# Experts' rows added into the output in DRAM by accumulating scatters

## The diff under test

The output itself takes the place of `answers`. In each of the mixing's four chunks, once the mixing's result has been added, SyncE stores the residual rows to the output. The destination number is now the token's number for both choices. The scatters carry an addition, so that DRAM's row is read, added to and written; each expert's scatters wait for the completion of those of the expert before, since two experts may hold the same token. The buffer of answers, its fills with zeros, its loads, the additions on VectorE and the stores at the end are gone.

```diff
 class MoeInputs:
-        self.empty, self.zero = sb("empty", [P, SLOTS // P, ROW]), sb("zero", [P, TILES * P])
+        self.empty = sb("empty", [P, SLOTS // P, ROW])
...
-        self.answers = nc.dram_tensor("mo_answers", [2 * TOKENS, P], F32).ap()
...
-        g.memset(self.zero[:, :], 0.0).then_inc(self.blank_ready, 1)
...
     def clear(self, sp):
-        sp.wait_ge(self.blank_ready, 3)
+        sp.wait_ge(self.blank_ready, 2)
...
-        for k in range(2):
-            sp.dma_start(self.answers[k * TOKENS:(k + 1) * TOKENS, :].rearrange("(p a) d -> p (a d)", p=P),
-                         self.zero[:, :]).then_inc(self.zeroed, 16)
+    def store(self, sp, out, x_res, c):
+
+        sp.dma_start(out[c * CW:(c + 1) * CW, :].rearrange("(a p) d -> p a d", p=P),
+                     x_res[:, c * CW:(c + 1) * CW].rearrange("p (a d) -> p a d", a=TPC)).then_inc(self.stored, 16)
...
 mid_phase, @block.sync
             load_next(sp)
+            for c in range(CHUNKS):
+                sp.wait_ge(xw_added, c + 1)
+                moe.store(sp, out, x_res, c)
...
 mid_phase, choose(c)
-                link(v.scalar_tensor_tensor(rows[:, c * TPC:(c + 1) * TPC, P + EXPERTS:ROW], full(hot[1]), float(TOKENS),
-                                            every(tokens[:, c * TPC:(c + 1) * TPC]), ALU.mult, ALU.add))
+                link(v.tensor_copy(rows[:, c * TPC:(c + 1) * TPC, P + EXPERTS:ROW], every(tokens[:, c * TPC:(c + 1) * TPC])))
...
 moe_phase, @block.sync
-            for i in range(2):
-                sp.wait_ge(ye_out[i], 16 * 3 * (EXPERTS // 2))
-            for c in range(CHUNKS):
-                for k in range(2):
-                    at = k * TOKENS + c * CW
-                    sp.dma_start(got[:, k, c * TPC:(c + 1) * TPC, :],
-                                 answers[at:at + CW, :].rearrange("(a p) d -> p a d", p=P)).then_inc(got_loaded[c], 16)
...
 moe_phase, @block.gpsimd
-            pool.wait_ge(zeroed, 32)
+            pool.wait_ge(stored, 16 * CHUNKS)
             for e in range(EXPERTS):
                 pool.wait_ge(ye_ready, e + 1)
+
+                if e:
+                    pool.wait_ge(ye_out[(e - 1) % 2], 16 * 3 * ((e - 1) // 2 + 1))
                 for n, (_, r) in enumerate(SLOT_TILES):
-                    g.indirect_dma_start(answers, bass.IndirectOffsetOnAxis(to[0:r, 3 * e + n:3 * e + n + 1], 0), ye[e % 2][0:r, n, :],
-                                         None, bounds_check=2 * TOKENS - 1, oob_is_err=False).then_inc(ye_out[e % 2], 16)
+                    g.indirect_dma_start(out, bass.IndirectOffsetOnAxis(to[0:r, 3 * e + n:3 * e + n + 1], 0), ye[e % 2][0:r, n, :],
+                                         None, bounds_check=TOKENS - 1, oob_is_err=False, compute_op=ALU.add).then_inc(ye_out[e % 2], 16)
+            for i in range(2):
+                pool.wait_ge(ye_out[i], 16 * 3 * (EXPERTS // 2))
...
 moe_phase, @block.scalar
-            for c in range(CHUNKS):
-                act.wait_ge(y_ready, c + 1)
-                act.dma_start(out_tiles[:, c * TPC:(c + 1) * TPC, :],
-                              x_res[:, c * CW:(c + 1) * CW].rearrange("p (a d) -> p a d", a=TPC)).then_inc(stored, 16)
-            act.wait_ge(stored, 16 * CHUNKS)
...
 moe_phase, @block.vector
-            for c in range(CHUNKS):
-                dve.wait_ge(got_loaded[c], 32)
-                x = x_res[:, c * CW:(c + 1) * CW]
-                for k in range(2):
-                    last = v.tensor_tensor(x, x, got[:, k, c * TPC:(c + 1) * TPC, :].rearrange("p a d -> p (a d)"), ALU.add)
...
```

More of the change, by code:

```diff
@@ L899, in __init__ @@
         self.w2 = [sb(f"w2_{i}", [P, KB, P]) for i in range(2)]
-        self.empty, self.zero = sb("empty", [P, SLOTS // P, ROW]), sb("zero", [P, TILES * P])
+        self.empty = sb("empty", [P, SLOTS // P, ROW])
         self.slots = nc.dram_tensor("mo_slots", [SLOTS, ROW], F32).ap()
-        self.answers = nc.dram_tensor("mo_answers", [2 * TOKENS, P], F32).ap()
-        self.blank_ready, self.emptied, self.zeroed = (
-            ctx.enter_context(nc.semaphore("mo_" + n)) for n in ("blank_ready", "emptied", "zeroed"))
+        self.blank_ready, self.emptied, self.stored = (
+            ctx.enter_context(nc.semaphore("mo_" + n)) for n in ("blank_ready", "emptied", "stored"))
         self.consts_loaded, *self.w1_loaded = (ctx.enter_context(nc.semaphore(n)) for n in ("mo_consts", "mo_w1_0", "mo_w1_1"))
@@ L1113, in __init__, with mid_phase @@
         self.scattered = ctx.enter_context(nc.semaphore("ro_scattered"))
-def mid_phase(nc, ahead, wkv, moe, state, x_res, sem_of, load_next):
+def mid_phase(nc, ahead, wkv, moe, state, x_res, out, sem_of, load_next):
     with ExitStack() as ctx:
@@ L1600, in _, with moe_phase @@
             place(LAST)
-def moe_phase(nc, inputs, state, a, out, x_res, sem_of):
+def moe_phase(nc, inputs, state, a, out, sem_of):
     with ExitStack() as ctx:
@@ L1616, in moe_phase @@
         sem = sem_of("mo")
-        slots, answers, emptied, zeroed = inputs.slots, inputs.answers, inputs.emptied, inputs.zeroed
+        slots, stored = inputs.slots, inputs.stored
         SPP = SLOTS // P
@@ L1626, in moe_phase @@
         ye = [sb(f"ye{i}", [P, 3, P]) for i in range(2)]
-        got = sb("got", [P, 2, TILES, P])
         slot_banks = bank("slots0"), bank("slots1")
@@ L1638, in moe_phase @@
         ye_out = [sem(f"ye_out{i}") for i in range(2)]
-        got_loaded = [sem(f"got_loaded{c}") for c in range(CHUNKS)]
-        half_added, y_ready, stored = sem("half_added"), sem("y_ready"), sem("stored")
         CONSTS = 16 * 8
         block = ctx.enter_context(nc.Block())
-        out_tiles = out.rearrange("(a p) d -> p a d", p=P)
         @block.sync
@@ L1846, in two_layer_program @@
         moe_inputs, state = MoeInputs(ctx, nc), RouteState(ctx, nc)
-        mid_phase(nc, ahead, wkv_inputs, moe_inputs, state, x_res, sem_of, load_moe)
-        moe_phase(nc, moe_inputs, state, moe, out, x_res, sem_of)
+        mid_phase(nc, ahead, wkv_inputs, moe_inputs, state, x_res, out, sem_of, load_moe)
+        moe_phase(nc, moe_inputs, state, moe, out, sem_of)
 def kernel(**inputs):
```

## What the kernel has to compute

```python
x = x + L1_attn(layernorm(x))           # the mixing; x is then the residual
x_flat = layernorm(x).reshape(2048, 128)
gates = softmax(x_flat @ router_w + router_b)        # 8 experts
_, topk_idx = top_k(gates, 2)                        # each token goes to two experts
mask = one_hot(topk_idx, 8).sum(1)
pos = cumsum(mask, axis=0) - 1                       # place in the expert, capacity 320
valid = mask * (pos < 320) > 0
# buf[e, pos] = x_flat for the valid pairs
h = gelu(buf @ w1 + b1)                              # 128 -> 512
out = h @ w2 + b2                                    # 512 -> 128
y = sum over e of out[e, pos] * gates * valid
x = x + y
```

## Baseline

| what | value |
|---|---|
| time, median of 3 (lowest to highest) | 485.17 us (484.74 to 488.48) |
| profiled execution, its own time | 487.04 us |
| its span | 485.1 us |
| TensorE / VectorE / ScalarE / GpSimd busy | 357.6 / 274.7 / 237.3 / 181.9 us |
| DMA moved | 19.80 MB, mean 41 GB/s |
| fill of `answers` with zeros | 2 DMAs of 1024 KB, 12.6 us each to landing |
| loads of `answers` | 8 DMAs of 256 KB, 5.0 us median to landing |
| stores of the output | 4 DMAs of 256 KB, 2.8 us median to landing |

### Profiler output for the unedited kernel

The page is one execution under the profiler, slowest core; times in us unless marked ns, Lnnn a source line. Parts: engine busy times, 40 slices in busy tenths (PEclk is TensorE's granted clock), DMA queues, the critical chain, the costliest instruction groups (busy, mean ns, idle before and its releaser), DMA issues. The chain is left out here.

```text
span 485.1 us, 6923 instructions
## 1 busy us (share of the span) xinstructions
PE 357.6 (74%) x2345; PEld 221.0 (46%) x2345; DVE 274.7 (57%) x677; ACT 237.3 (49%) x419; POOL 181.9 (37%) x342
## 2 busy tenths in 40 slices
PE   1789897999999999987999846867474201799910
PEld 1344444465656556454655513534333200487800
DVE  4746455558677684857566394579767630122314
ACT  1747566649485776733534255653635200543300
POOL 3043418154453627882430130004241173035540
PEclk9959799799999999999899987979666555799965
DMA  8400000000000000000000083000000002333228
GB/s 167 135 1 0 2 0 2 1 1 0 2 1 1 0 3 1 2 1 0 1 1 1 12 263 166 1 1 32 18 28 15 5 17 70 77 100 121 94 61 226
DMA packets 32257, 19.80 MB, mean 41 GB/s; under 512 B 12146, under 2 KB 29955, under 8 KB 31840
## 3 DMA queue, kind: packets, MB, share of 16 engines
q1 hardware_dynamic: 26128, 14.92, 10.9%
q0 software_dynamic: 1920, 2.89, 2.0%
q10 hardware_dynamic: 4176, 1.57, 1.3%
HBM read 12.12 MB, written 8.29 MB: 42 GB/s over the span
## 5 line engine op out<-in xcount | busy, mean ns | idle before, releaser
L601 DVE TENSOR_TENSOR at_attn<-at_sim,at_attn 128x1024 f32<-128x1024 f32 x64 | 75.3, 1217 | 20.7 <-ACT at_attn L455 20.5
L455 ACT ACTIVATE at_attn<-at_sim 128x1024 f32<-128x1024 f32 x64 | 62.2, 1026 | 44.3 <-PE at_sim L239 43.9
L256 PE MATMUL at_av<-at_attn,at_v_raw 128*64 128x256 f32 x512 | 69.9, 420 | 0.5 <-DVE at_v_raw L592 0.5
L1221 POOL DMA_INDIRECT mo_slots<-ro_rows,ro_put x32 | 32.7, 1022 | 85.6 <-DVE ro_put L1561 77.1
L732 POOL TENSOR_TENSOR at_osq<-at_ob 128x512 f32<-128x512 f32 x32 | 34.1, 1069 | 62.0 <-ACT at_ob L463 61.4
L239 PE MATMUL at_sim<-at_q,at_k 32*128 32x256 f32 x512 | 46.8, 432 | 11.6 <-DVE at_attn L601 9.7
L256 PEld LDWEIGHTS at_av<-at_attn,at_v_raw 128*64 128x64 f32 x512 | 37.0, 149 | 28.9 <-issue 15.7
L592 DVE TENSOR_TENSOR at_v_raw<-at_v_raw,at_key_factor 128x1024 f32<-128x1024 f32 x16 | 20.8, 1302 | 38.0 <-POOL at_key_factor L752 38.0
L239 PEld LDWEIGHTS at_sim<-at_q,at_k 32*128 32x128 f32 x512 | 27.7, 197 | 28.8 <-DVE at_attn L601 15.8
L1680 POOL DMA_INDIRECT mo_answers<-mo_ye,mo_to x24 | 22.8, 950 | 40.9 <-DVE mo_ye L1780 36.0
L205 PE MATMUL at_misc<-at_w_v,at_xnT 128*128 128x512 f32 x64 | 34.8, 644 | 0.7 <-ACT at_sq_v L433 0.6
(11 more groups left out here) (244 smaller groups left out, 640.7 us busy)
## 6 DMA issues: line engine op xcount, KB each, us to landing
mo_w<-in_L_ffn_w SPq DMA_DIRECT2D x16, 256.0 KB, 3.0
mo_answers<-mo_zero SPq DMA_DIRECT2D x2, 1024.0 KB, 12.6
mo_got<-mo_answers SPq DMA_DIRECT2D x8, 256.0 KB, 5.0
mo_slots<-mo_empty SPq DMA_DIRECT2D x1, 1440.0 KB, 10.4
mo_xe<-mo_slots SPq DMA_DIRECT2D x5, 256.0 KB, 4.5
x_res<-in_L_attn_tokens SPq DMA_DIRECT2D x4, 256.0 KB, 3.3
out<-x_res ACTq DMA_DIRECT2D x4, 256.0 KB, 2.8
at_w_v<-in_L_attn_Wkv ACTq DMA_DIRECT2D x1, 512.0 KB, 5.8
```

What stands on the lines that cost most here:

```text
L256: last = mm(av[e * DV:(e + 1) * DV, half * T:(half + 1) * T], v_raw[b % 2][:, j, h * DV:(h + 1) * DV], attn[(2 * Q + half) % 4][:, e, j, : ...
L455: nc.scalar.activation(attn[n % 4][:, :, :, :].rearrange("p e j t -> p e (j t)"), sim[half][:, :, :], ACT.Relu).then_inc(relu_ready, 1)
L601: v.tensor_tensor(r, sim[half][:, :, :], r, ALU.mult).then_inc(attn_ready, 1)
L1221: g.indirect_dma_start(moe.slots, bass.IndirectOffsetOnAxis(put[k][:, t:t + 1], 0), rows[:, t, :], None, bounds_check=SLOTS - 1, oob_is_er ...
```

## Timing with the edit

Run time went up by 1.9%.

The changed kernel took 495.39 us (median of 10, 493.63 to 497.31), the kernel before 486.07 us in the same comparison (484.74 to 488.48): ratio 1.0188, 95% interval 1.0164 to 1.0211, so 9.3 us slower. The profiled execution has a span of 492.6 us and a time of its own of 494.4 us.

What follows compares the result with a forecast made beforehand. If landings grow, GpSimd's scatters pace the chain: first issue at 430.1, plus 7 x (2.75 + L) + 2.55 + L, is 451.9 + 8L. With L = 3.0 the time is near 476 us, range 469.5 to 486.

Steps and rivals of the forecast that it cites:

- The saving: At the kernel's tail, after the last scatter lands: answer loads, VectorE additions and output stores leave the path, 14.9 us.
- The form of the turn: GpSimd's time per expert in the scatter chain: 2.75 + L us, with L the landing after the last issue starts.
- The issue: GpSimd starting each scatter: mostly fixed, 0.91 us for 64 rows and 0.97 for 128, so it should hardly grow.
- The hand-over: GpSimd's wait between one expert's scatters landing and the next expert's issue: 0.2 us.
- The landing: Completion of an expert's last adding scatter, which reads DRAM first: L estimated at 3.0 us, against 2.13 before.
- The other side: Scatters on GpSimd: landings of 5.0 us or equal issue growth make 7.8 us per expert, end 492; slower: 0.14.

## Review

### Why the prediction was wrong

**The main cause.** Each expert's scatters now have to wait until the expert's before have landed, and in the adding form of the scatter both the issues and the landings are longer. Together they make a turn of 7.8 us for an expert on GpSimd, and GpSimd sets the end. The matmuls need 5.15 us, as the chain of the kernel before shows (up, then down):

```profile
443.76 2.35 PE mo_h L1700 x8
446.11 2.80 PE mo_y L1709 x24
```

There an expert's scatters began 5.0 to 5.6 us after those of the one before, the last one's aside (the prediction read 5.2 to 5.5), and GpSimd had been idle for 1.6 to 2.1 us in front of them. Each half alone uses up this idle time and little more: with the order alone most turns took 5.5 us (the first, with a landing of 5.0, took 8.3), with the addition alone 5.4 to 5.7. With neither half, the early stores kept, the kernel took 473.1 us; with the order alone 478.8; with the addition alone 478.2; with both 495.4. The two add 5.7 and 5.1 us by themselves and 22.3 together.

**The saving was right.** The prediction let the loads of the answers, the last additions and the last stores go from the path, 14.9 us. The kernel that has the early stores and neither half of the cost was 12.7 us faster than the one before. The rest is the closing below, which took 2.5 us there.

**The form of the turn was right, its terms were not.** The prediction wrote GpSimd's turn as 2.75 + L us: 2.55 from the first to the third issue, 0.2 for the wait, and a landing L that it took at 3.0 with no row for an adding scatter, in all 5.75. Measured were 3.72 + 0.83 + 3.24 = 7.8.

- *The issue* was the step that failed. The prediction saw that 64 rows take 0.91 us and 128 rows 0.97, took the issue for nearly fixed, and concluded that it would hardly grow. It is nearly fixed within one form of the instruction; the adding form is longer at both sizes, 1.55 us for 128 rows and 1.42 for 64. That makes 1.17 us more in every turn, and with the last three issues 9.4 us, as much as the whole loss of 9.3 us.
- *The hand-over* was put at 0.2 us without a row for it. From the landing to the next issue it took 0.83 us: about 0.1 until GpSimd's queue takes up the next scatter, then 0.7 in short queue instructions and gaps in which the profile shows no wait. The trace before had a like figure: VectorE's last product for the seventh expert ended at 461.00 and its first scatter began at 461.77. That makes 0.63 us more in every turn, 4.4 in all.

```profile
460.33 0.67 DVE L1780 TENSOR_SCALAR mo_ye<-mo_ye,mo_gate 128x128 f32<-128x128 f32 x3 [0.16 <-DVE mo_ye L1776]
461.77 0.97 POOL L1680 DMA_INDIRECT mo_answers<-mo_ye,mo_to  x1 [1.83 <-DVE mo_ye L1780]
```

- *The landing* was well estimated, 3.24 us as the mean of seven (4.5 and 3.8 for the first two experts, 2.5 to 3.1 after them) against 3.0. That makes 1.8 us in all, the last landing included.
- *The closing* was left out. After the last landing GpSimd has a DRAIN of 2.1 us, and the span ends 2.9 us after that landing. In the kernel before, GpSimd's DRAIN ran under the loads.

These are 9.4 us for the issues, 4.4 for the hand-overs, 1.8 for the landings and 2.9 for the closing. The first scatter came 1.8 us earlier than before, a lead that was already there at 255 us, before the change acts. The sum is 16.7 us, against 16.6 between the end that the prediction put at 476 and the 492.6 of the trace.

**The other side was named.** As the strongest way to a slower kernel the prediction had GpSimd at 7.8 us for an expert and the end at 492 us, by landings of 5 us or by issues that grow as much in sum. It came to 7.80 and 492.6, by the issues and the hand-over, not by the landings. That the end fits so closely is in part chance: the closing of 2.9 us that the prediction had not counted and the lead of 1.8 us nearly cancel. The mechanism was seen; too little weight was given to an issue form of which the trace had no row.

**What was not the cause.** VectorE waits 33.7 us for landings before it can write an answer tile, the largest wait behind the start of the experts. With eight tiles in place of two that wait is gone, and the kernel took 495.9 us, as with two.

### What to carry to other kernels

When a wait for a landing goes into a loop, add up the whole turn of the engine that waits: its issues, the landing, and the hand-over from landing to next issue (0.83 us here); compare it with the pace of the loop, not with zero. A cost that looks fixed over sizes is fixed for that form of the instruction only: a form that the trace doesn't have gets a wide range, and the range times the number of turns is the risk. Two costs that each fit nearly into an engine's idle time may not fit together; here the order and the addition cost 5.7 and 5.1 us alone and 22.3 together.

### What the hardware showed that was not expected

The adding scatters move the same bytes in far more packets. These are the DMA views from 425 to 494 us (queue, kind: packets, MB, share of 16 engines in that stretch), first of the kernel before, then of the changed one:

```profile
q0 software_dynamic: 768, 1.24, 5.7%
```

```profile
q0 software_dynamic: 2944, 1.24, 21.3%
```

For the same 1.24 MB there are 3.8 times as many packets, and they hold the DMA engines 3.7 times as long. In the records of the adding scatters the packets with data are of 512 bytes, one row; in those of the plain ones nearly all are of 2048 or 4096 bytes. The median landing was 2.2 us with plain scatters in the same order and 3.3 with adding ones. Whether the packets are what makes the landing longer, no run here shows.

The Trainium skill, on the page "DMA: Bandwidth & Descriptors", section "SWDGE vs HWDGE vs iDMA", says that for DMAs issued from GpSimd software on that engine works out the descriptors, and that an accumulating DMA can be issued from there only. The trace agrees in so far as the form of the DMA changes GpSimd's own time, from 0.97 to 1.55 us for an issue with 128 rows.

The same page, in "Rules for kernel authors", says that an accumulate reads its destination and writes it later with nothing holding the bytes in between, so that another access has to wait for its semaphore; this is why the change has the order at all. No run here shows a lost addition: the adding scatters ran without the order only with destinations that no two experts share.
